# Block 2 of a graph-attention kernel: helper steps one per unit, layer norms and transposed evictions dealt out anew over the engines, values in pieces of two key tiles

## What was changed

- The table BESIDE is filled anew: most units hold one or two helper steps in place of clusters of four. The rest of a batch is spread over the two batches behind it (x2t to ln3 two batches later, with two buffers "posts" in place of "post"); the last batch has a table of its own, in which both remains run.
- The graph convolution is issued one row tile a unit ("ag0a" to "ag0") where it was two at a time, and "w2" in halves.
- Values: two key tiles every second unit, where it was four key tiles in two units out of eight.
- All lower halves of the transposed tiles are copied by DVE; before, ACT copied 12 of the 32.
- Normalising for ln2 and ln3 moves from DVE to POOL. That of lng, with gain and offset, is done by DVE in scalar_tensor_tensor operations; before, DVE normalised and POOL applied gain and offset.
- The softmax denominators are spread and transposed ("rt") and multiplied into the transposed output. The output was transposed back, scaled and transposed again ("or", "ot").
- The transposed tile that h1t writes has its own buffer, gT.
- On PE and DVE the transposes and their copies of an earlier unit come ahead of the unit's scores and of its mask pass.
- Two batches at each end are unrolled and two passes of the loop stay, each of two batches (before: one at each end, three passes).

```diff
 BESIDE = {
-    0: (["ln1_stats0"], []), 1: ([], ["ln1_stats1"]), 3: (["ln1_relu0"], ["ln1_relu1"]), 4: ([], ["h1t0"]),
-    5: (["h1t1"], ["x1b"]), 6: (["g0"], ["g1", "or0", "gsplit", "or1"]), 7: ([], ["ot0"]),
-    8: (["ot1"], ["wo0", "gmid"]), 10: (["wo1"], ["ln2_stats0", "ln2_stats1"]), 11: (["ag0a"], []),
-    12: (["ag0"], ["ln2_apply0"]), 13: ([], ["ag1a", "ln2_apply1", "ag1"]), 15: (["lng_stats0"], ["x2t0"]),
-    16: (["lng_stats1", "x2t1"], ["w10"]), 17: (["w11"], ["lng_apply0", "lng_apply1"]), 18: ([], ["w12"]),
-    19: (["w13"], ["lng_relu", "keep"]), 20: (["gelu"], []), 21: (["w20"], ["w21"]),
-    22: (["x1t0"], ["x1t1", "ln3_stats0"]), 23: (["q0"], ["q1", "qstack"]), 24: (["v0"], ["ln3_stats1", "v1"]),
-    25: (["k0"], ["k1", "kstack"]), 27: ([], ["ln3_apply0"]), 28: (["ln3_apply1"], []),
+    0: (["v0"], ["v1", "ln1_stats0"]), 1: ([], ["ln1_stats1"]), 2: (["x2t0"], ["x2t1", "ln1_mv"]), 3: ([], ["w10", "ln1_nmr"]),
+    4: ([], ["w11", "ln1_relu0"]), 5: ([], ["w12", "ln1_relu1"]), 6: (["h1t0"], ["w13"]), 7: (["h1t1"], ["g0", "gelu"]),
+    8: ([], ["g1"]), 9: ([], ["gsplit"]), 10: ([], ["w20a", "rden"]), 11: ([], ["w20", "gmid"]), 12: ([], ["w21a"]),
+    13: (["w21"], ["ag0a", "x1b"]), 14: ([], ["ag0b", "ln3_stats0"]), 15: ([], ["ag0c", "ln3_stats1"]),
+    16: ([], ["ag0", "ln3_mv", "ln3_apply"]), 17: (["rt0"], ["rt1"]), 18: ([], ["ag1a", "lng_stats0"]), 19: ([], ["ag1b"]),
+    20: ([], ["ag1c"]), 21: ([], ["ag1"]), 22: ([], ["lng_stats1", "lng_mv", "wo0"]), 23: ([], ["wo1", "lng_apply0"]),
+    24: ([], ["lng_apply1"]), 25: ([], ["lng_relu", "keep"]), 26: (["x1t0"], ["x1t1", "ln2_stats0"]), 27: ([], ["q0", "ln2_stats1"]),
+    28: ([], ["q1", "qstack", "ln2_mv", "ln2_apply"]), 29: ([], ["k0"]), 30: ([], ["k1", "kstack"]), 31: ([], []),
 }
-POST2 = ("x1b", "or0", "or1", "ot0", "ot1", "wo0", "wo1", "ln2_stats0", "ln2_stats1", "ln2_apply0", "ln2_apply1", "x2t0", "x2t1",
-         "w10", "w11", "w12", "w13", "gelu", "w20", "w21", "ln3_stats0", "ln3_stats1", "ln3_apply0", "ln3_apply1")
+BESIDE_LAST = {
+    0: (["v0"], ["v1"]), 1: (["x2t0"], ["x2t1"]), 2: (["w10"], ["w11"]), 3: ([], ["w12"]), 4: ([], ["w13"]), 5: ([], ["gelu"]),
+    6: (["w20a"], ["w20"]), 7: (["w21a"], ["w21", "x1b"]), 8: ([], ["ln3_stats0"]), 9: ([], ["ln3_stats1", "ln3_mv", "ln3_apply"]),
+    10: ([], ["rden"]), 14: (["rt0"], ["rt1"]), 15: ([], ["wo0"]), 16: ([], ["wo1", "ln2_stats0"]),
+    17: ([], ["ln2_stats1", "ln2_mv", "ln2_apply"]), 22: (["x2t0'"], ["x2t1'"]), 23: ([], ["w10'"]), 24: ([], ["w11'"]),
+    25: ([], ["w12'"]), 26: ([], ["w13'"]), 27: ([], ["gelu'"]), 28: (["w20a'"], ["w20'"]),
+    29: (["w21a'"], ["w21'", "ln3_stats0'"]), 30: ([], ["ln3_stats1'", "ln3_mv'"]), 31: ([], ["ln3_apply'"]),
+}
+POST_A = ("rden", "x1b", "rt0", "rt1", "wo0", "wo1", "ln2_stats0", "ln2_stats1", "ln2_mv", "ln2_apply")
+POST_B = ("x2t0", "x2t1", "w10", "w11", "w12", "w13", "gelu", "w20a", "w20", "w21a", "w21", "ln3_stats0", "ln3_stats1",
+          "ln3_mv", "ln3_apply")
 BANKED = ("h1t0", "h1t1", "g0", "g1", "ag0", "ag1", "x1t0", "x1t1", "q0", "q1", "k0", "k1", "v0", "v1",
-          "or0", "or1", "ot0", "ot1", "wo0", "wo1", "x2t0", "x2t1", "w10", "w11", "w12", "w13", "w20", "w21")
-PREP2 = [s for u in sorted(BESIDE) for half in BESIDE[u] for s in half if s not in POST2]
+          "rt0", "rt1", "wo0", "wo1", "x2t0", "x2t1", "w10", "w11", "w12", "w13", "w20", "w21")
+PART_OF = {"ag0a": "ag0", "ag0b": "ag0", "ag0c": "ag0", "ag1a": "ag1", "ag1b": "ag1", "ag1c": "ag1", "w20a": "w20", "w21a": "w21"}
+AFTER = {"gsplit": "g1", "lng_stats0": "ag0", "lng_stats1": "ag1", "ln2_stats0": "wo0", "ln2_stats1": "wo1",
+         "ln3_stats0": "w20", "ln3_stats1": "w21"}
+def lag_of(s):
+    name = s.rstrip("'")
+    if name in POST_B:
+        return 2 - (s != name)
+    return 1 if name in POST_A else 0 if name in ("v0", "v1") else -1
+PREP2 = [s for u in sorted(BESIDE) for half in BESIDE[u] for s in half if lag_of(s) < 1]
 UNITS = T * H
 QT = 2
 QN = QT * P
 QU = QT * H
-AV_AT = (10, 12)
-LO_BY_SCALAR = (1, 9, 12, 14, 23, 25, 26, 27, 28, 29, 30, 31)
-COPY_AT = 12
+AV_AT = 10
+COPY_AT = AV_AT + QU
...
         def scale(c, n, k):
             L = ln[c]
-            i = n * 2 + k
-            hold(L["mv_done"], i + 1)
-            if c == "next" and k == 1:
-                hold(h1_done, n * 2 + 2)
-            nc.gpsimd.tensor_scalar(L["ve"][:, :], L["mv"][:, :, 1], 1.0, EPS, ALU.mult, ALU.add).then_inc(L["ve_done"], 1)
-            nc.gpsimd.tensor_scalar(L["nm"][:, :], L["mv"][:, :, 0], -1.0, 0.0, ALU.mult, ALU.add).then_inc(L["ve_done"], 1)
-            hold(L["ve_done"], i * 2 + 2)
+            hold(L["ve_done"], n * 2 + k + 1)
             nc.gpsimd.tensor_tensor(L["rstd"][:, :], L["ve"][:, :], neg_half[:, :], ALU.pow).then_inc(L["rstd_done"], 1)
+        def apply_pool(c, n, k, rows_, done):
+            L = ln[c]
+            hold(L["rstd_done"], n * 2 + k + 1)
+            nc.gpsimd.tensor_tensor(rows_, rows_, bc(L["mv"][:, :, 0], D), ALU.subtract).then_inc(done, 1)
+            hold(done, n * 2 + 1)
+            nc.gpsimd.tensor_tensor(rows_, rows_, bc(L["rstd"][:, :], D), ALU.mult).then_inc(done, 1)
...
-            if s == "lng_stats1":
-                scale("next", n, 1)
-            if s == "lng_apply1":
-                hold(lng_applied, n * 1 + 1)
-                nc.gpsimd.tensor_tensor(gf, gf, rows_b("g1"), ALU.mult).then_inc(lng_affine, 1)
-                hold(lng_affine, n * 2 + 1)
-                nc.gpsimd.tensor_tensor(gf, gf, rows_b("be1"), ALU.add).then_inc(lng_affine, 1)
...
-                nc.scalar.activation(fT[:, cols], bank, ACT.Copy).then_inc(aux_free, 1)
+                nc.scalar.activation((gT if s[0] == "h" else fT)[:, cols], bank, ACT.Copy).then_inc(aux_free, 1)
...
         def statistics(c, n, k, src, half):
             L = ln[c]
-            i = n * 2 + k
             for t in range(HT * half, HT * (half + 1)):
                 ins = nc.vector.bn_stats(L["stats"][:, t, :], src[:, t, :])
-            if half == 0:
-                return
-            if c == "next" and k == 1:
-                hold_dve(L["rstd_done"], i)
-            ins.then_inc(L["stats_done"], 1)
+            if half == 1:
+                ins.then_inc(L["stats_done"], 1)
+        def moments(c, n, k):
+            L = ln[c]
+            i = n * 2 + k
             hold_dve(L["stats_done"], i + 1)
             for t in range(T):
                 ins = nc.vector.bn_aggr(L["mv"][:, t, :], L["stats"][:, t, :])
             ins.then_inc(L["mv_done"], 1)
-        def apply(c, n, k, rows_, half, done):
+            hold_dve(L["mv_done"], i + 1)
+            nc.vector.tensor_scalar(L["ve"][:, :], L["mv"][:, :, 1], EPS, None, ALU.add).then_inc(L["ve_done"], 1)
+        def apply(c, n, k, rows_, done):
             L = ln[c]
-            nc.vector.wait_ge(L["rstd_done"], n * 2 + k + 1)
-            for t in range(HT * half, HT * (half + 1)):
-                ins = nc.vector.tensor_scalar(rows_[:, t, :], rows_[:, t, :], L["nm"][:, t:t + 1], L["rstd"][:, t:t + 1],
-                                              ALU.add, ALU.mult)
-            if half == 1:
-                ins.then_inc(done, 1)
+            hold_dve(L["rstd_done"], n * 2 + k + 1)
+            for t in range(T):
+                ins = nc.vector.tensor_scalar(rows_[:, t, :], rows_[:, t, :], L["mv"][:, t, 0:1], L["rstd"][:, t:t + 1],
+                                              ALU.subtract, ALU.mult)
+            ins.then_inc(done, 2)
+        def apply_affine(n, half):
+            L = ln["next"]
+            tiles = range(HT * half, HT * (half + 1))
+            hold_dve(L["rstd_done"], n * 2 + 2)
+            for t in tiles:
+                ins = nc.vector.scalar_tensor_tensor(out=gf[:, t, :], in0=gf[:, t, :], scalar=L["mv"][:, t, 0:1],
+                                                     in1=vecs["g1"][:, :], op0=ALU.subtract, op1=ALU.mult)
+            ins.then_inc(lng_applied, 1)
+            hold_dve(lng_applied, n * 2 + half + 1)
+            for t in tiles:
+                ins = nc.vector.scalar_tensor_tensor(out=gf[:, t, :], in0=gf[:, t, :], scalar=L["rstd"][:, t:t + 1],
+                                                     in1=vecs["be1"][:, :], op0=ALU.mult, op1=ALU.add)
+            ins.then_inc(lng_affine, 1)
...
+            if s[:2] == "ag":
+                ins = convolve(HT * int(s[2]) + "abcd".index(s[3:] or "d"))
...
-        post = sb("post", [P, T, D], F32)
+        posts = sb("posts", [P, 2, T, D], F32)
...
         def batches(eng, body):
-            body(0, 0, 0)
-            with eng.Fori(0, (B - 2) // 2) as i:
-                for k in (1, 2):
+            for bt in (0, 1):
+                body(bt, bt % 2, bt)
...
+                if s == "rden":
+                    hold(rden_done, n * 1 + 1)
+                    nc.gpsimd.tensor_copy(rdenx[:, :].rearrange("p (u d) -> p u d", d=HD), bc(rden[:, :], HD))\
+                        .then_inc(rdenx_done, 1)
...
```

(145 more changed lines are left out.)

253 lines of the change are left out of this document (121 added, 132 removed).

## The program it belongs to

```python
def block_2(x, L_norm, adjacency):           # B, N, D, H = 8, 1024, 128, 4; hid = 256
    h_in = relu(layernorm(x))                            # ln1
    xp = einsum('mn,bnf->bmf', L_norm, h_in)             # graph convolution
    h = relu(layernorm(xp @ Wc + bc, g1, be1))           # lng
    x1 = h + h_in
    q, k, v = heads(x1 @ Wq), heads(x1 @ Wk), heads(x1 @ Wv)
    scores = where(adjacency > 0, q @ k.T / sqrt(32), -1e9)
    o = merge(softmax(scores) @ v) @ Wo + bo
    x2 = layernorm(x1 + o, g2, be2)                      # ln2
    m = gelu(x2 @ W1 + b1) @ W2 + b2
    return x + layernorm(x2 + m, g3, be3)                # ln3
```

## The kernel as it stood

| | before |
|---|---|
| time, median of 3 runs | 1382.93 us (1378.59 to 1384.38) |
| time of the profiled execution | 1381.81 us |
| its span | 1380.0 us, 28320 instructions |
| PE busy | 1173.2 us (85%) |
| DVE busy | 885.4 us (64%) |
| ACT busy | 826.5 us (60%) |
| POOL busy | 406.7 us (29%) |
| block 1 | about 0 to 436 us |
| block 2, first batch / next six / last batch | about 110 / 111 to 114 each / 104 us |
| tail | about 59 us, from 1321 us |

### Profiler output for the unedited kernel

How to read it: one execution, slowest core, us unless ns; L and a number is a source line. 1 busy time by engine, 2 the same in 40 slices (tenths; PEclk the granted TensorE clock), 3 DMA queues, 4 the chain that set the end, 5 groups by cost and what they waited for, 6 DMA issues and landing times.

```text
span 1380.0 us, 28320 instructions
## 1 busy us (share of the span) xinstructions
PE 1173.2 (85%) x10162; PEld 763.8 (55%) x10162; DVE 885.4 (64%) x2074; ACT 826.5 (60%) x1468; POOL 406.7 (29%) x404
## 2 busy tenths in 40 slices
PE   4699999999984888899899798888889889988853
PEld 2455555555662555665566475565566557554532
DVE  5776767767743575676776567667666667666632
ACT  3444554445412658668758757957766885785731
POOL 3333333333320210342332232323234223222121
PEclk9899999999996999999999999999999999999976
DMA  6001101110002002002002101200200210210011
GB/s 191 16 1 32 31 0 30 30 30 18 14 16 69 2 16 54 2 16 67 19 2 70 34 1 47 55 2 28 75 2 1 70 32 2 54 32 1 17 31 31
DMA packets 65231, 42.84 MB, mean 31 GB/s; under 512 B 2256, under 2 KB 62032, under 8 KB 65104
## 3 DMA queue, kind: packets, MB, share of 16 engines
q1 hardware_dynamic: 65104, 41.17, 10.8%
HBM read 22.28 MB, written 12.58 MB: 25 GB/s over the span
## 4 chain that ended last, share of the span: by engine, by line
PE 40%; ACT 12%; DVE 8%; issue 6%; POOL 2%; DMA 0%; DVEq 0%; ACTq 0%; SPq 0%; POOLq 0%
PE banks L1661 10%; PE banks L1650 7%; PE banks L383 6%; PE banks L1676 5%; ACT prob L1431 4%; PE banks L371 3%; DVE prob L1563 3%; PE banks L1634 3%; PE banks L1626 2%; PE banks L415 2%; PE banks L364 2%; ACT h1x L268 1%; ACT pt L1452 1%; ACT pt L1441 1%; ACT hid L1426 1%
## 5 line engine op out<-in xcount | busy, mean ns | idle before, releaser
L1563 DVE CUSTOM_DVE_ANT_0 prob<-banks,off 128x1024 f32<-128x1024 f32 x256 | 310.3, 1218 | 191.8 <-PE banks L1650 188.9
L1431 ACT ACTIVATE prob<-prob,ntop 128x1024 f32<-128x1024 f32 x256 | 294.4, 1150 | 27.9 <-DVE ntop L1563 20.7
L1661 PE MATMUL banks<-ident,prob 128*128 128x128 f32 x2048 | 278.7, 280 | 30.1 <-ACT pt L1441 22.8
L1661 PEld LDWEIGHTS banks<-ident,prob 128*128 128x128 f32 x2048 | 230.0, 143 | 129.2 <-issue 93.9
L1452 ACT ACTIVATE pt<-banks 128x512 f32<-128x512 f32 x256 | 153.2, 598 | 83.9 <-PE banks L1661 82.1
L1650 PE MATMUL banks<-qk 32*128 32x512 f32 x512 | 148.8, 658 | 42.1 <-DVE ntop L1563 28.1
L1650 PE MATMUL banks<-kswap,qswap 32*128 32x512 f32 x512 | 148.8, 658 | 0.0
L760 ACT ACTIVATE prob<-banks,nmax 128x1024 f32<-128x1024 f32 x64 | 71.3, 1113 | 122.9 <-DVE nmax L882 122.8
L1068 PE MATMUL banks<-hT 128*128 128x512 f32 x256 | 127.1, 620 | 6.3 <-ACT prob L760 4.8
L1572 DVE COPY pt<-banks 128x512 f32<-128x512 f32 x160 | 109.7, 686 | 30.7 <-PE banks L1661 30.6
L1676 PE MATMUL banks<-pt,vrow 128*32 128x256 f32 x2048 | 125.9, 387 | 0.7 <-issue 0.7
(11 more groups left out here) (152 smaller groups left out, 1716.2 us busy)
## 6 DMA issues: line engine op xcount, KB each, us to landing
xin<-in_x SPq DMA_DIRECT2D x8, 512.0 KB, 4.5
pt<-in_adj SPq DMA_DIRECT2D x8, 512.0 KB, 10.5
after_block<-xn SPq DMA_DIRECT2D x8, 512.0 KB, 3.5
h1x<-after_block SPq DMA_DIRECT2D x8, 512.0 KB, 4.1
x_of_two_batches<-h1x SPq DMA_DIRECT2D x8, 512.0 KB, 3.2
qswap<-qk SPq DMA_DIRECT2D x16, 256.0 KB, 3.4
hid<-x_of_two_batches SPq DMA_DIRECT2D x8, 512.0 KB, 5.5
hid<-after_block SPq DMA_DIRECT2D x8, 512.0 KB, 4.0
```

Of the source, the lines that this page charges most:

```text
L1431: nc.scalar.activation(prob[:, u % SLOTS, :], prob[:, u % SLOTS, :], ACT.Exp, bias=ntop[:, u:u + 1], scale=-1.0, accum_out=den[:, par, u:u ...
L1563: nc.vector.tensor_tensor_reduce(prob[:, u % SLOTS, :], scores[u % 2], off[:, u // H, :], 1.0, 3.0e38, ALU.add, ALU.min, ntop[:, u:u + 1]) ...
L1661: ins = nc.tensor.transpose(banks[:, BANK_T + half, P * q:P * (q + 1)], prob[:, u % SLOTS, P * t:P * (t + 1)], ident[:, :])
```

## Expected

PE, busy 97.4 of 111 us a batch, was taken as the bound, with gains only from its idle time. Middle batches 33 us, first batch 4, tail and loop pass 5, about 42 us in all, gave 1341 us (1300 to 1374).

## Measured

The edit cost 3.2% of the run time.

| | before | after |
|---|---|---|
| time, median | 1380.76 us (4 runs) | 1424.03 us (1422.25 to 1425.51, 4 runs) |
| ratio, 95% interval | | 1.0315 (1.0277 to 1.0353) |
| span of the profiled execution | 1380.0 us | 1420.4 us |
| PE / DVE / ACT / POOL busy | 1173 / 885 / 826 / 407 us | 1206 / 930 / 777 / 420 us |

A forecast was written before the change was run, and what follows sets the result against it.

The forecast's parts named there:

- the net of removed and added waits: In each full batch, PE's removed waits less its added ones: about 5 to 6 us saved, 33 us over six middle batches.
- Removed waits: PE's waits for ACT's 12 copies and most on the aux bank go, together about 9 us a batch.
- lng on DVE: At units 22 to 25, where lng is normalised, PE was expected to wait for DVE, 4 to 5 us a batch.
- DVE's total: DVE's busy time in a full batch: up 8.2 us for copies, down about 4.5 us, from 75.7 to about 80 to 83.
- about 107 us: Forecast length of a full batch after the change, down from 111 to 114 us.
- The ends: First batch saves about 4 us; the last, taking over work, stays near 104 us.
- The loop's removed pass: One loop pass fewer, forecast together with the tail to save about 5 us.
- The tail: The kernel's end, forecast together with the loop's removed pass to save about 5 us.
- The way named for the other side: DVE, over 80 us in uneven pieces, makes every score pair late: batches 115 us, about 1400 us; slower by over 0.5%: 0.07.

## Looking back

### Why the prediction was wrong

The forecast was 1341 us, 3% faster; measured were 1424.03 us, ratio 1.0315 (1.0277 to 1.0353).

**The main cause.** The change took away many short waits of PE and made long ones behind three pieces of each batch: 3.4 us behind the gelu on ACT, 2.3 us behind the two lng passes on DVE, 0.8 and 1.7 us behind the halves of ln1's relu on ACT. After the waits of 3.4, 2.3 and 1.7 us PE worked for some microseconds at the lower of TensorE's two levels (granted clock 0.50 in the stretch after the gelu, which is 1.2 GHz; eight transposes 1.97 us in place of 1.04 us). With the gelu alone made an identity the changed kernel fell by 30 us to 1394.0 us, the kernel before by only 11 us to 1369.3 us. With lng's first pass and half of the relu pieces left out it fell by 45 us to 1378.8 us, the kernel before by 7 to 9 us with about half as much taken from the same pieces. With all three lightened and the tail reordered it took 1343.4 us, below the kernel before without its gelu. So the loss comes in the main from where these pieces stand, not from their work. These runs make the pieces lighter; no run moved one of them to another place with its work kept.

The Trainium skill, "TensorE: Matmul & The Clock Gate", section "HAM oscillation — how this bites in real kernels", describes a kernel in which PE waits for a DMA between its bursts of matmuls and starts each next burst throttled to half rate. The traces here agree in kind, with waits for other engines in the place of the DMA: in five middle batches PE's idle time went from 66.7 to 70.4 us and its busy time from 495.7 to 517.4 us, at a mean clock of 0.94 against 0.99. So of the 25.5 us that these batches lost, 21.8 us are slower work and 3.7 us are waiting.

**The step that failed** is the net of removed and added waits, about 5 to 6 us a batch in favour of the change. The prediction took the 13.6 us of PE's idle time in a batch as a sum from which about 9 us go (aux bank and ACT's copies) and to which 4 to 5 us come (lng). The side of what comes lacked the gelu, the relu and the clock; in place of a gain the middle batches lost 5.1 us each.

- Removed waits: right in kind. The waits of 0.7 to 0.8 us on the aux bank and those for ACT's copies are gone from the list, and dropping a transposition took work from PE. Two new waits of helper steps, 1.5 and 1.2 us, were in no term. With all three long pieces light PE's idle time in five middle batches was 39.8 us in place of 66.7 us, 5.4 us less a batch, about the net that the prediction gave; but that kernel has less to do on ACT and DVE, so it is the most that was there under the long waits.
- lng on DVE: the wait was named at the right units, 22 to 25. In a middle batch it was 2.3 us behind the copy, with smaller ones around it; the clock fell behind it, which the sum had not priced.
- gelu: not priced at all, though the table moves it from unit 20 to unit 7. ACT did become less busy, 80.9 to 74.9 us a batch, but in its queue two table loads of 1.28 us and a pass of 1.91 us hold back the next exponential by 4.5 us, however idle ACT is on average. The piece was as long before; what the change took away was PE's filler around it, a 1.93 us group of values ahead and 4 us of w2 behind. After, values come as 0.97 us pieces and only g1 stands beside the gelu.
- relu of ln1: also not priced. Each half (1.65 us) went ahead of an exponential, and PE's transposes of the second half's own result waited 1.7 us for it.
- The clock: not in the sum. No wait in the middle batch used for the sum was over 1.6 us and its clock stood at 1.00, so nothing in it hinted at a price; the tail of the kernel before, with its long waits and a clock of 0.71, did.
- DVE's total was right (80.0 us, forecast 80 to 83), and "about 107 us" for a batch was what the schedule gave without its gaps: 105 to 107 us in the kernel with all three pieces light, if one of 110 us at a loop boundary is left out.
- The ends. The first batch was to save about 4 us and grew by 3.1 us. The last was to keep its time and grew by 15.9 us: the rest of one more batch runs in it, with a second gelu, and with the gelus as identities it fell by 7.1 us. The loop's removed pass saved little: before, the last pair of scores took 8.7 and 7.7 us in place of 4.4 us at the end of two passes, after it 9.1 and 8.0 us in place of 6.0 us, also at two, which is 2.5 us less in all.
- The tail was forecast to gain and lost 4 us. On POOL the previous batch's ln3, four passes of 1.9 to 2.4 us, runs ahead of the last batch's first steps. Moving the load of x1b alone ahead of it gave 1423.2 us, nothing; moving the spread of the denominators as well, in the kernel with all pieces light, brought the last projection's eviction 5.1 us nearer to the last scores, of which 2.5 us arrived at the end.

**The way named for the other side** (a busier DVE makes every pair of scores late, about 1400 us) had the sign and not the mechanism. With the order within a unit put back, so that DVE's mask pass comes first again, the kernel took 1436.0 us, 12 us more: the new order helps. Most pairs of scores were not late; a few were, by up to 5 us, and the worst of them behind ACT. That DVE also carries the 12 extra copies was not undone in any run; the kernel with all pieces light keeps them and has batches of 105 to 107 us.

What stays open: how the 45 us of lng and relu divide between the two, since one run lightened both, and what a kernel with the pieces moved and their work kept would take. How much is clock and how much is wait is known only as a total: in five middle batches the gelu as an identity took 11.2 us of busy and 12.7 us of idle time away, lightening lng and relu 15.5 and 16.9 us, so about half each.

### What to carry to other kernels

Judge a new schedule by its longest single pieces, not by busy sums: for every in-order queue ask what stands behind its longest item and how much work the bottleneck engine has ready in the meantime. Spreading helper work evenly also removes the thick fillers that hid such an item, so a gelu with its table loads must keep one beside it. When a chain of waits ends on a load, look at what stands behind it in the same queue before expecting a gain from moving it.

### What the runs showed of the hardware

- Short waits of PE can cost its clock, and the length of the wait alone does not tell. In a middle batch of the kernel after the granted clock fell behind a wait of 3.4 us (0.50 in the 5 us from 920 us), behind one of 2.3 us that came 3.1 us of work after one of 1.5 us, and behind one of 1.68 us that came 1.1 us of work after one of 0.8 us (0.66 in the 5 us from 905 us). In the first batch of the kernel before, a wait of 1.68 us, with one of 1.29 us soon behind it, left the clock at 1.00, and so did the waits up to 1.6 us in its middle batch.
- A switch of ACT's table took 1.28 us, twice a gelu. The Trainium skill, "ScalarE: Activation LUTs", section "What ACT_TABLE_LOAD costs", gives about 1283 ns for the load, and the trace agrees; it adds a drain of about 1.38 us, which does not show here: the pass starts 0.01 us after the load's end, and the load 0.02 us after the end of the ACT instruction before it.
- A tensor_scalar of DVE can be held for the rest of a POOL pass. In the tail of the kernel after, one over 128x8 took 2.01 us in place of 0.17 us and ended with POOL's tensor_tensor beside it (1351.57 + 2.34 = 1353.91 us); of the eight normalising pieces of lng in a middle batch of the kernel before, seven took 0.34 us and the first 2.39 us, started 0.1 us after a POOL pass and ended 0.1 us after it, at 947.0 us. The Trainium skill, "SBUF — State Buffer", section "Terms", says that DVE and GpSimd share a pair of ports that one of them holds for a whole instruction, and these two cases agree.

```profile
1351.57 2.34 POOL L1440 TENSOR_TENSOR hid<-hid,v_be 128x1024 f32<-128x1024 f32 x1 [26.75 <-DMA hid<-after_block]
```

```profile
1351.93 2.01 DVE L324 TENSOR_SCALAR ve_last<-mv_last 128x8 f32<-128x8 f32 x1
```
